# Feed-forward projections moved into the ring of PSUM buffers of the feed-forward attention, the bias added by GpSimd, and the centring of v's weights done once

## The diff under test

- The 24 projection units of a pass (k, q and v for two pairs of heads, 4 units each, a unit of 128 x 512 in PSUM) become entries of the attention's ring of three buffers, two units to an entry. Five units come before the first scores, four entries lie around the first three groups, and the rest follow between groups up to group 40. v's matmuls are 128 wide, before 256.
- The attention's order of work goes by units of (tile of queries, pair of heads): the first pair for four tiles, then the second pair for these, then tile by tile. The fixup (reciprocal and scaling) is done per unit, 32 times in place of 16; v is scaled by its gate on eviction.
- VectorE evicts all projections; ScalarE evicts none.
- VectorE spreads the bias once into an SBUF tile, and GpSimd adds it to the 16 tiles of `x`.
- v's weights are centred only in f = 0, in its first 16 groups, and stored in DRAM (bf16); f = 0 and f = 2 load them from there together with the weights of q and k.
- The stages of the next layernorm (statistics, norm, turning) follow the new times of the outputs.

```diff
-FFN_BLOCKS = [(hp, qt, kt) for qt in range(NT) for hp in range(2) for kt in range(NT)]
+FFN_UNITS = [(qt, hp) for hp in range(2) for qt in range(4)] + [(qt, hp) for qt in range(4, NT) for hp in range(2)]
+UNITS = len(FFN_UNITS)
+TILE_UNIT = [FFN_UNITS.index((qt, 1)) for qt in range(NT)]
+OUT_SLOT = [u + 3 for u in TILE_UNIT]
+PROJ = [("k", 0, j) for j in range(4)] + [("q", 0, 0)] + [("v", 0, j) for j in range(4)] + [
+    ("k", 1, j) for j in range(4)] + [("q", 1, 0)] + [("v", 1, j) for j in range(4)] + [
+    ("q", hp, j) for j in range(1, 4) for hp in range(2)]
+PROJ_LATER = {0: (8, 9), 2: (10, 11), 4: (12, 13), 6: (14, 15), 8: (16, 17), 12: (18,), 18: (19,), 24: (20,), 32: (21,),
+              40: (22, 23)}
...
-FFN_RING = [("scores", 0), ("scores", 1), ("scores", 2)]
+FFN_RING = [("bias", 0), ("proj", (0, 1)), ("proj", (2, 3)), ("proj", (4, 5)), ("scores", 0), ("proj", (6, 7)),
+            ("scores", 1), ("scores", 2)]
 for _n in range(0, FFN_GROUPS, 2):
     FFN_RING += [("scores", _m) for _m in (_n + 3, _n + 4) if _m < FFN_GROUPS]
-    if _n % 8 == 2 and _n > 16:
-        FFN_RING.append(("out", _n // 8 - 2))
+    if _n in PROJ_LATER:
+        FFN_RING.append(("proj", PROJ_LATER[_n]))
+    if _n in OUT_AT:
+        FFN_RING.append(("out", OUT_AT[_n]))
...
 def dve_ffn_attn(v, k, c, f):
+    def evict(units):
+        for n, u in enumerate(units):
+            kind, hp, j = PROJ[u]
+            bank = ffn_buffer(k, "proj", units)[:, n * 512:(n + 1) * 512]
+            if kind == "v":
+                out = k.vstrips.rearrange("p (h t c) -> p h t c", h=FK, t=NT)[:, 2 * hp:2 * hp + 2, 4 * j:4 * j + 4, 0:64]
+                gate = k.gate_row[:, 2 * hp:2 * hp + 2][:, :, None, None].broadcast_to([128, 2, 4, 64])
+                v.tensor_tensor(out, bank.rearrange("p (t s d) -> p s t d", t=4, s=2), gate, ALU.mult)._wait_ge(
+                    k.fq, PROJS * f + u + 1).then_inc(*c.on(k.fq_ev))
+            else:
+                w = "qk".index(kind)
+                v.tensor_scalar((k.qsel, k.ksel)[w][:, hp * S + j * 512:hp * S + (j + 1) * 512], bank,
+                                k.bias_col[:, 2 * w + hp:2 * w + hp + 1], k.gate_col[:, hp:hp + 1],
+                                ALU.add, ALU.mult)._wait_ge(k.fq, PROJS * f + u + 1).then_inc(*c.on(k.fq_ev))
...
     def centre_values(ch):
-        v.reduce_sum(k.wv_mean, strip, axis=AX.X)._wait_ge(k.d_wv, 16 * (8 * b + ch + 1)).then_inc(*c.on(k.dve))
+        v.reduce_sum(k.wv_mean, strip, axis=AX.X)._wait_ge(k.d_wv, 16 * (ch + 1)).then_inc(*c.on(k.dve))
         v.tensor_scalar(k.wv_mean, k.wv_mean, -1.0 / 128, None, ALU.mult)._wait_ge(*c.at).then_inc(*c.on(k.dve))
-        v.tensor_tensor(k.wselg[:, ch * D:(ch + 1) * D].rearrange("p (h d) -> p h d", h=NH), strip,
+        if ch >= 2:
+            v.wait_ge(k.d_wc[ch % 2], 16 * (ch // 2))
+        v.tensor_tensor(k.v_rows[ch % 2][:, 0:D].rearrange("p (h d) -> p h d", h=NH), strip,
                         k.wv_mean[:, :, None].broadcast_to([128, NH, 128]), ALU.add)._wait_ge(*c.at).then_inc(*c.on(k.wv))
...
+    evict((0, 1))
+    spread_bias()
+    evict((2, 3))
+    evict((4, 5))
+    if f == 0:
+        dve_lambda(v, k, c)
+    evict((6, 7))
+    for n in range(0, FFN_GROUPS, 2):
+        if n % 4 == 0 and n:
+            slot(n // 4 - 1)
+        if n in PROJ_LATER:
+            evict(PROJ_LATER[n])
+        if centring and n < 2 * NC:
+            centre_values(n // 2)
...
 def pool_ffn(g, k, b, ci):
+    for tt in range(NT):
+        if f == 0 and tt % 2 == 0:
+            ch = tt // 2
+            if ch:
+                g.wait_ge(k.wv, ch)
+            g.dma_start(out=k.wv_strip, in_=w["attn_wvT"][ch * 128:(ch + 1) * 128, :]).then_inc(k.d_wv, 16)
+        if ci == 0:
+            g.wait_ge(k.d_x[tt], 16 * (b + 1))
+        g.tensor_tensor(k.x_tile(tt), k.x_tile(tt), k.bias_wide, ALU.add)._wait_ge(k.xb, f + 1).then_inc(k.xa, 1)
     if ci == 0:
...
+        for ch in range(NC):
+            if ch:
+                g.wait_ge(*z_landed(k, f, 3 + ch))
+            rows = slice(ch * 128, (ch + 1) * 128)
+            for i, name in enumerate(("attn_wqT", "attn_wkT")):
+                g.dma_start(out=slot[i][:, ch * D:(ch + 1) * D], in_=w[name][rows, :]).then_inc(k.d_aw[i], 16)
+            g.dma_start(out=k.wselg[:, ch * D:(ch + 1) * D], in_=k.wvc_d[rows, :]).then_inc(k.d_aw[2], 16)
```

More of the change, by code:

```diff
@@ L165, in __init__ @@
         self.wsel = self.wselg[:, 0:6144]
-        self.z_ring = [self.zstrip[:, i * 256:(i + 1) * 256] for i in range(3)]
-        self.zt_ring = [self.zstrip[:, 768 + i * 256:1024 + i * 256] for i in range(3)]
+        self.z_ring = [self.zstrip[:, i * 256:(i + 1) * 256] for i in range(4)]
+        self.zt_ring = [self.zstrip[:, 1024 + i * 256:1280 + i * 256] for i in range(3)]
+        self.bias_wide = self.wselg.bitcast(F32)[:, 3072:4096]
         self.qsel = self.qk_strm[:, 0:4096]
@@ L175, in __init__ @@
         self.p_ffn = ([scr12[:, i * 1024:(i + 1) * 1024] for i in range(4)] + [self.pt[:, 0:1024], self.pt[:, 1024:2048]],
-                      [self.reg_a[:, i * 1024:(i + 1) * 1024] for i in range(6)])
+                      [self.reg_a[:, c0 * S:c0 * S + 1024] for c0 in (0, 1, 2, 4)] + [
+                          self.zstrip[:, i * 1024:(i + 1) * 1024] for i in (2, 3)])
         self.q_turned = [self.qk_strm[:, i * 1024:(i + 1) * 1024] for i in range(4)] + [
@@ L205, in __init__ @@
         self.d_wo = a("d_wo")
-        self.d_aw = [a(f"d_aw{i}") for i in range(2)]
+        self.d_aw = [a(f"d_aw{i}") for i in range(3)]
         self.d_wv = a("d_wv")
+        self.d_wc = [a(f"d_wc{i}") for i in range(2)]
         self.d_qk = [a(f"d_qk{i}") for i in range(4)]
@@ L349, with norm_slots @@
 LN_GROUPS = [g for b in range(NB) for g in (TWOS[:7] + ONES[14:] if b else ONES, TWOS, TWOS[:7] + ONES[14:])]
+NEXT_STATS = list(range(11, 22)) + [23, 25, 27, 29, 31]
+def norm_slots(groups, stats_slot):
+    at = {}
+    for lo, hi in groups:
+        for j in range(lo, hi):
+            at.setdefault(stats_slot[hi - 1] + 2 + j - lo, []).append(j)
+    return at
+FIRST_NORMS = norm_slots(TWOS[:7], OUT_SLOT)
+NEXT_NORMS = norm_slots(TWOS[:7] + ONES[14:], NEXT_STATS)
 def rstd_count(L, tt):
@@ L358, in ffn_buffer, with z_landed @@
     return k.psc[FFN_AT[kind, n] % 3]
[L361 to L363 removed]
+def z_landed(k, f, i):
+    return k.d_zf[i % 3], 16 * ((6, 5, 5)[i % 3] * f + i // 3 + 1)
 def core_buffer(k, kind, n):
@@ L412, in pe_router @@
         t.wait_ge(k.s_acc, 16 * R)
+        if R % 2 == 0:
+            t.wait_ge(k.fr, 16 * R)
         for half in range(2):
@@ L442, in ln2_run @@
     return k.big_b.rearrange("p (t c) -> p t c", t=NT)[:, NT - hi:NT - lo, ch * 128:(ch + 1) * 128][:, ::-1, :]
[L445 to L472, removed]
-        for ch in range(NC):
[L474 to L497, removed]
@@ L500, in ffn_released, with pe_ffn_bias_row @@
-def ffn_released(t, k, f, at):
[L502 to L508, removed]
+def pe_ffn_bias_row(t, k, f):
+    t.wait_ge(k.d_wo, 16 * (f + 1))
+    t.wait_ge(k.route["gbv"], f + 1)
+    for half in range(2):
+        for h in range(2):
+            i = t.matmul(ffn_buffer(k, "bias", 0)[0:1, half * 512:(half + 1) * 512], k.gbv[:, h:h + 1],
+                         k.wo[:, h * 1024 + half * 512:h * 1024 + (half + 1) * 512],
+                         start=(h == 0), stop=(h == 1))
+    i.then_inc(k.route["crow"], 1)
@@ new lines, in pe_ffn_bias_wide, with pe_ffn_project @@
+def pe_ffn_bias_wide(t, k, f):
+    t.wait_ge(k.route["crow_ev"], f + 1)
+    for half in range(2):
+        i = t.matmul(ffn_buffer(k, "bias", 0)[:, half * 512:(half + 1) * 512], k.ones_row_f32,
+                     k.bo_row[f % 2][:, half * 512:(half + 1) * 512], start=True, stop=True)
+    i.then_inc(k.route["bias"], 1)
+def pe_ffn_project(t, k, f, L, units):
+    ffn_released(t, k, f, FFN_AT["proj", units])
+    for n, u in enumerate(units):
+        kind, hp, j = PROJ[u]
+        bank = ffn_buffer(k, "proj", units)[:, n * 512:(n + 1) * 512]
+        if kind == "v":
+            pe_ffn_values(t, k, f, hp, j, bank).then_inc(k.fq, 1)
+        else:
+            pe_ffn_heads(t, k, f, L, "qk".index(kind), hp, j, bank).then_inc(k.fq, 1)
@@ new lines, in pe_ffn_heads @@
+def pe_ffn_heads(t, k, f, L, w, hp, qb, bank):
+    if qb == 0:
+        t.wait_ge(k.wpair, 4 * f + 2 * hp + (1 if w else 2))
+    if w == 1 and hp == 0 and qb == 0:
+        for i in (14, 15) if L else range(8, 16):
+            t.wait_ge(*ln_landed(k, L, i))
+    for ch in range(NC):
+        wp = k.pair_weights(f, w, hp)[:, ch * 128:(ch + 1) * 128]
+        if f % 2:
+            for lo, hi in LN2_RUNS[qb]:
+                i = t.matmul(bank[:, (lo - 4 * qb) * 128:(hi - 4 * qb) * 128], wp, ln2_run(k, ch, lo, hi),
+                             start=(ch == 0 and lo == 4 * qb), stop=(ch == NC - 1 and hi == 4 * qb + 4))
+        else:
+            i = t.matmul(bank, wp, k.big_b[:, ch * S + qb * 512:ch * S + (qb + 1) * 512],
```

(244 more changed lines are left out.)

75 lines of the change are left out of this document (21 added, 54 removed).

## What the kernel has to compute

```
x = x + 0.5 * ffn(layernorm(x))
x = x + attn(layernorm(x))
x = x + 0.5 * ffn(layernorm(x))
```

```
dist = softmax(mean(x @ Wr + br, axis=1));  top_vals, top_idx = top_k(dist, 4)
g = the gates of the 4 heads
Q, K, V = g * (x @ Wq + bq)[heads], g * (x @ Wk + bk)[heads], g * (x @ Wv + bv)[heads]
out = softmax(Q @ K.T / 8) @ V          # 4 heads, no mask, 2048 x 2048
return out.reshape(B, S, 256) @ Wo + bo
```

## The kernel as it stood

| | before |
|---|---|
| time, median of 3 | 1839.06 us (1818.61 to 1996.53) |
| profiled execution, slowest core | 1839.1 us span (the 8 cores: 1802.2 to 1839.1) |
| TensorE busy | 1573.7 us, 86% |
| ScalarE busy | 1227.6 us, 67% |
| VectorE busy | 1207.5 us, 66% |
| GpSimd busy | 296.1 us, 16% |
| chain that ended last, by engine | TensorE 56%, ScalarE 24%, VectorE 8%, DMA 6%, issue 4% |

### Its profile

How to read it: one execution, slowest core, us unless ns; L and a number is a source line. 1 busy time by engine, 2 the same in 40 slices (tenths; PEclk the granted TensorE clock), 3 DMA queues, 4 the chain that set the end, 5 groups by cost and what they waited for, 6 DMA issues and landing times.

```text
span 1839.1 us, 51654 instructions; the slowest of 8 cores (1802.2 to 1839.1 us)
## 1 busy us (share of the span) xinstructions
PE 1573.7 (86%) x21076; PEld 1057.5 (58%) x21076; DVE 1207.5 (66%) x2633; ACT 1227.6 (67%) x1528; POOL 296.1 (16%) x440
## 2 busy tenths in 40 slices
PE   6788799997899997698859778999889999958886
PEld 1365544446777886365534555444567888835654
DVE  6456678885578878366656377888757778856122
ACT  1159855458889994149931998555688899811996
POOL 2201100003322321201121010000222332310000
PEclk9799999998999998799979999999999999979998
DMA  9615733338122224315753265333642222240122
GB/s 231 100 31 89 126 67 88 77 86 182 37 42 46 46 36 59 48 48 151 172 130 78 58 120 102 75 87 81 156 88 37 49 42 43 38 67 14 42 81 89
DMA packets 264873, 148.91 MB, mean 81 GB/s; under 512 B 230260, under 2 KB 236420, under 8 KB 264648
## 3 DMA queue, kind: packets, MB, share of 16 engines
q1 hardware_dynamic: 230502, 71.61, 20.4%
q0 software_dynamic: 33088, 73.74, 17.4%
q10 hardware_dynamic: 1058, 0.27, 0.1%
HBM read 78.66 MB, written 33.62 MB: 61 GB/s over the span
## 4 chain that ended last, share of the span: by engine, by line
PE 56%; ACT 24%; DVE 8%; DMA 6%; issue 4%; another core or an unknown queue 1%; POOL 0%; DVEq 0%; POOLq 0%
PE ps L586 18%; PE ps L678 12%; ACT reg_a L791 12%; PE ps L655 7%; PE ps L634 5%; ACT scr L791 5%; PE ps L477 4%; PE ps L493 3%; ACT scr L863 3%; PE ps L480 2%; ACT pt L791 2%; DMA big_b<-qk_strm 2%; DMA zstrip<-zstrip 2%; ACT qk_strm L863 1%
## 5 line engine op out<-in xcount | busy, mean ns | idle before, releaser
L863 ACT ACTIVATE scr<-ps 128x1024 bf16<-128x1024 f32 x364 | 353.6, 1031 | 43.8 <-PE ps L655 43.2
L532 PE MATMUL ps<-qk_strm 64*128 64x128 bf16 x4096 | 197.2, 221 | 84.9 <-ACT reg_a L791 36.4
L791 ACT ACTIVATE reg_a<-ps 128x1024 bf16<-128x1024 f32 x256 | 237.0, 1119 | 3.1 <-PE ps L532 2.9
L678 PE MATMUL ps<-big_b,scr 128*128 128x129 bf16 x2912 | 226.4, 223 | 12.3 <-DVE zstrip L1174 5.2
L586 PE MATMUL ps<-big_b,reg_a 128*128 128x512 bf16 x1024 | 226.6, 379 | 3.3 <-DVE zstrip L1033 3.3
L532 PEld LDWEIGHTS ps<-qk_strm 64*128 64x128 bf16 x4096 | 124.9, 95 | 150.6 <-issue 139.7
L678 PEld LDWEIGHTS ps<-big_b,scr 128*128 128x128 bf16 x2912 | 176.6, 99 | 40.3 <-issue 21.5
L863 ACT ACTIVATE qk_strm<-ps 128x1024 bf16<-128x1024 f32 x180 | 179.7, 1032 | 19.0 <-PE ps L655 18.6
L791 ACT ACTIVATE scr<-ps 128x1024 bf16<-128x1024 f32 x172 | 168.3, 1097 | 8.4 <-PE ps L532 8.3
L586 PEld LDWEIGHTS ps<-big_b,reg_a 128*128 128x128 bf16 x1024 | 100.1, 98 | 124.5 <-issue 4.2
L1373 POOL TENSOR_TENSOR scr<-scr,tri_bf 128x256 bf16<-128x256 bf16 x174 | 117.5, 679 | 282.7 <-ACT scr L863 282.7
(11 more groups left out here) (166 smaller groups left out, 2649.2 us busy)
## 6 DMA issues: line engine op xcount, KB each, us to landing
x_res<-x POOLq DMA_DIRECT2D x32, 512.0 KB, 7.8
y<-x_res POOLq DMA_DIRECT2D x32, 512.0 KB, 3.5
vhat_d<-vprod SPq DMA_DIRECT2D x32, 258.0 KB, 2.8
zstrip<-attn_wvT POOLq DMA_DIRECT2D x16, 512.0 KB, 4.8
qhat_d<-zstrip SPq DMA_DIRECT2D x32, 256.0 KB, 2.7
big_b<-vhat_d POOLq DMA_DIRECT2D x4, 1032.0 KB, 9.0
big_b<-attn_wqT POOLq DMA_DIRECT2D x16, 256.0 KB, 6.1
big_b<-attn_wkT POOLq DMA_DIRECT2D x16, 256.0 KB, 4.8
```

The costliest lines, as they stand in the source:

```text
L532: i = t.matmul(pw[:, hi * 512 + j * 128:hi * 512 + (j + 1) * 128], k.ksel[hi * 64:(hi + 1) * 64, hp * S + kt * 128:hp * S + (kt + 1) * 128 ...
L678: i = t.matmul(k.pb[m % 2][:, hi * 129:(hi + 1) * 129], k.p_core[n % 6][:, c0:c0 + 128], k.values(kt)[:, p * 129:(p + 1) * 129], start=(kt ...
L791: s.activation(out=k.p_ffn[ci][n % 6], in_=ffn_buffer(k, "scores", n), func=AF.Exp, scale=0.125)._wait_ge(k.fs, FFN_GROUPS * f + n + 1).th ...
L863: s.activation(out=k.p_core[n % 6], in_=core_buffer(k, "scores", n), func=AF.Exp, scale=0.125)._wait_ge(k.cs, CORE_GROUPS * b + n + 1).the ...
```

## A guess before measuring

A merged pass was floored by TensorE's 141 us, with ScalarE's limit close at 143; passes were put at 152 to 162. Terms: 13 - 3 x 18 = -41 us, so about 1798 us, 8 in 10 between 1750 and 1850.

## Timing with the edit

New time over old: 1.0439, so slower.

The changed kernel took 1916.76 us (median), beside 1835.34 us for the kernel before (six runs each): a ratio of 1.0439, 95% interval 1.0353 to 1.0526. It is slower by 4.4%, where 2% faster was forecast. The ratio compares fast executions alone; one execution of the kernel before and two of the changed kernel are left out of it, in which the cores of one die ran at a lower clock and longer.

A forecast was written before the change was run, and what follows sets the result against it.

The forecast's parts named there:

- should stay off the path: All passes: GpSimd's bias adds and the doubled fixups were expected to cost no time; no term in the sum.
- The contrary way that the prediction named: VectorE's in-order queue starves the three-buffer ring; passes two to four gain nothing, first loses 35 us: 1875 us; slower 0.16.
- The length forecast for the last pass: Last feed-forward pass: 152 us for a merged pass, 162 where weights and norms come late, against 177.3 before.
- about 18 for a pass: Passes two, three and four: overlapping projections with the attention's exponentials saves about 18 us in each.
- the forecast saving of 41 us: Whole kernel: first pass 13 us longer, three later passes 18 us shorter each, so about 1798 us.
- The first pass: Feed-forward pass one, with centring of v's weights: 15 + 65 + 105 = 185 us, 13 more than before.
- The second pass: Feed-forward pass two: about 18 us saved, as in passes three and four.

## Afterwards

### Why the prediction was wrong

**The main cause.** The changed kernel took 1916.8 us beside 1835.3, 4.4% more, and 69 of these 81 us come from VectorE's program order: it puts the eviction of each output (the add to `x`) behind a fixup (reciprocal and scaling of a unit's attention result) that isn't ready yet. The attention of a pass is 128 groups of scores, four to a unit. If unit u completes a tile, TensorE issues the tile's output with group 4u+14; VectorE comes to its add only after the fixup of unit u+3, whose last group is 4u+15. The output occupies one of three shared PSUM buffers until then. TensorE waited 82.6 us for these adds, 52 times (20.3 us in the last pass), where it waited 3.0 us before. With the add put ahead of the fixup, and nothing else changed, the kernel took 1847.4 us and the ratio fell from 1.044 to 1.0065 (1.0026 to 1.0103); TensorE's waits for the add, counted in the same way, fell to 4.8 us. When TensorE issued the outputs two groups later instead, the wait for the add went too, but the time fell to 1875.7 us only, as evictions of projections then stood behind adds whose outputs are issued later than these projections (TensorE waited 32.2 us for such evictions, 8.4 with the change as it was).

The Trainium skill says in PSUM — Partial Sum Buffer, section Engine vs sequencer instructions, that VectorE's queue is strictly first in, first out. The trace agrees: one add had its data at 1808.25 us and started at 1809.77, right behind the fixup.

**What failed in the prediction** is the sentence that GpSimd's bias adds and the doubled fixups "should stay off the path", a term put at nothing. The bias adds do: in the trace no engine waited for one. The busy time of the fixups does: VectorE was busy for 52.4 us of the last pass from its first projection on, beside 60.9 before. Their place in the order doesn't. The kernel before also had a fixup ahead of each add, but there the output of tile i came with group 8i+18 and that fixup needed group 8i+15; the change put the output one group ahead of what the fixup needs.

**The contrary way that the prediction named** was VectorE's in-order queue starving the ring, at 1875 us, with passes two to four gaining nothing. The mechanism was right and the size too small: these passes lost 15.3, 9.5 and 12.6 us. It was named with evictions, centring and normalisation, but not with the fixup, behind which the adds stood.

**The length forecast for the last pass held** once the order was mended, but not the saving. Forecast were 162 us; from its first projection to the end of its exponentials it took 164.0 with the add put first, beside 173.6 before and 183.1 with the change as it was. So overlapping the projections gains about 10 us there (8 by the medians of the eight cores), where the forecast had about 18 for a pass; it compared with 177.3 us, a window that runs 3.7 us past the last exponential. With the order mended, passes three and four were 10.6 and 8.6 us shorter than before on the slowest cores, and 3.2 and 6.5 us by the medians. So even then the forecast saving of 41 us was not reached: on the slowest cores the passes came to +18.5, +5.0, -10.6 and -8.6 us against before.

**The first pass** was forecast 13 us longer and came out 39 longer. The forecast added 15 us ahead of the centring, 65 for seven chunks, and 105 for the remaining exponentials. The chunks took 53 us (7.2 each, not 9), but some 24 us lay ahead of them and 134 behind them; the last term was the most short, and in it stand the waits for the adds. With the add put first it came to 111, and 17 us of the pass (median of the eight cores; 20.5 on the slowest) came back. Centring a chunk every four groups in place of every two took 1905.3 us, a ratio of 1.0395 whose interval (1.0298 to 1.0491) doesn't tell it from the change as it was: the turning of the first tile (its transposition by DMA) then stood behind eight stores in SyncE's queue (a wait of 12.8 us). With the adds put first, the centring spread and the stores put between the turnings, the kernel took 1829.4 us (ratio 1.0020, 0.9960 to 1.0080) and the first pass ended 13.7 us later than before (255.7 beside 242.0, medians of eight cores). That this is near the forecast 13 us is no confirmation of it, as the kernel is another one; how it divides between centring and the rest wasn't separated.

**The second pass** was forecast 18 us shorter; with the order mended it is still 5.0 us longer than before (213.1 beside 208.1; 5.7 by the medians). In the trace of the changed kernel GpSimd waits 80.0 us, 12 times, for a finished tile to be stored to DRAM before it loads the next sequence's tile into its place (61.5 us before), and the chain runs through these waits. No run took them away, so this part stays open.

### What to carry to other kernels

When engines share a ring of buffers, write down for each entry which instruction releases it and everything that stands ahead of that instruction on its engine; if one of these waits for work that is issued after the entry, the ring stops by that time, however idle the releasing engine is. A busy share (here VectorE at less than a third of the last pass) doesn't show it; the row "idle before, releaser" of the engine that waits does, and the fix can be two statements swapped. Moving the entry later is not the same fix, as it may put the next release behind this one.

### What the runs showed of the hardware

TensorE's stops of about 1.6 us, about one per output, went with a lower granted clock: 0.92 in the part of the last pass with the outputs (101 us; between the levels of 1.2 and 2.4 GHz, as a mean), with 16 us of waits of its scores for the add; 1.00 in the same part with the add put first, and 0.97 in the attention of the last pass before. The attention matmuls (128 x 65, L614) took 206 ns each instead of 194. Nothing but the order of the adds differs between these two kernels.

GpSimd took 2352 ns for an f32 add of 128 x 1024 from SBUF, 64 times. VectorE's add of the same size, with one operand in PSUM, took 1214. The Trainium skill's Trainium Architecture — The Big Picture, section The five engines, in one table, calls GpSimd twice as slow as VectorE in streaming elementwise work; 2352/1214 = 1.94 agrees, though VectorE's add is not the same instruction. VectorE's evictions of q and k (128 x 512) weren't slowed by it: 808 ns in the part where GpSimd added without a break, 805 before.
